# Input products over all 128 rows, layer-two turns as transposes, and a sweep of paired 64-column matmuls only

**Profiler page.** The page is one execution under the profiler, slowest core; times in us unless marked ns, Lnnn a source line. Parts: engine busy times, 40 slices in busy tenths (PEclk is TensorE's granted clock), DMA queues, the critical chain, the costliest instruction groups (busy, mean ns, idle before and its releaser), DMA issues.

```text
span 1005.8 us, 8506 instructions
## 1 busy us (share of the span) xinstructions
PE 985.9 (98%) x3768; PEld 409.8 (41%) x3768; DVE 115.6 (11%) x318; ACT 60.0 (6%) x122; POOL 0.2 (0%) x4
## 2 busy tenths in 40 slices
PE   7999999999999999999999999999999999999996
PEld 7833323333333343434343343433334444333333
DVE  1200200200020020002000012000002000032233
ACT  1210100000000000000000010000000000011111
POOL 0000000000000000000000000000000000000000
PEclk9999999999999999999999999999999999999898
DMA  8889999999989969994999968999977999989991
GB/s 350 368 359 421 421 422 421 389 414 422 378 315 424 421 241 371 381 423 159 363 389 370 422 250 322 403 357 394 368 261 304 422 347 335 335 310 423 422 421 57
DMA packets 51156, 361.46 MB, mean 359 GB/s; under 512 B 5808, under 2 KB 6064, under 8 KB 7600
## 3 DMA queue, kind: packets, MB, share of 16 engines
q1 hardware_dynamic: 49968, 358.83, 89.8%
q10 hardware_dynamic: 1152, 2.10, 0.5%
HBM read 358.81 MB, written 2.10 MB: 359 GB/s over the span
## 4 chain that ended last, share of the span: by engine, by line
PE 92%; DMA 6%; DVE 1%; ACT 0%; issue 0%; SPq 0%; ACTq 0%; DVEq 0%
PE banks_ps L377 46%; PE banks_ps L364 38%; DMA slots<-adj_chunks 5%; PE banks_ps L353 4%; PE banks_ps L396 3%; PE banks_ps L393 1%; DMA slots<-xT_halves 1%; DVE mixed L571 0%; DVE g L587 0%; DVE mixed L563 0%; DVE sums L582 0%; ACT squares L470 0%; ACT agg_sb L456 0%; ACT root L473 0%; ACTq L476 0%
## 5 line engine op out<-in xcount | busy, mean ns | idle before, releaser
L377 PE MATMUL banks_ps<-slots,yzy 128*64 128x512 f32 x2320 | 514.3, 598 | 3.6 <-DMA slots<-adj_chunks 2.3
L364 PE MATMUL banks_ps<-slots,yzy 128*128 128x512 f32 x888 | 393.9, 598 | 0.5 <-DMA slots<-adj_chunks 0.5
L377 PEld LDWEIGHTS banks_ps<-slots,yzy 128*64 128x64 f32 x2320 | 164.0, 138 | 338.4 <-issue 329.7
L364 PEld LDWEIGHTS banks_ps<-slots,yzy 128*128 128x128 f32 x888 | 164.8, 190 | 220.3 <-issue 217.8
L456 ACT COPY agg_sb<-banks_ps 64x512 f32<-64x512 f32 x52 | 30.1, 579 | 789.6 <-PE banks_ps L377 774.3
L563 DVE TENSOR_TENSOR mixed<-banks_ps,dinv 128x256 f32<-128x256 f32 x36 | 15.2, 424 | 517.2 <-PE banks_ps L396 516.8
L532 DVE TENSOR_TENSOR g<-banks_ps,g 128x512 f32<-128x512 f32 x8 | 5.5, 692 | 319.2 <-PE banks_ps L393 319.2
L353 PE MATMUL banks_ps<-mixed,slots 64*128 64x192 f32 x128 | 40.3, 527 | 1.3 <-DMA slots<-xT_halves 1.3
L353 PEld LDWEIGHTS banks_ps<-mixed,slots 64*128 64x128 f32 x128 | 39.6, 333 | 1.7 <-DVE from_agg L511 1.5
L396 PEld LDWEIGHTS banks_ps<-ident,agg_sb 64*128 64x128 f32 x288 | 28.2, 197 | 17.8 <-issue 9.5
L396 PE MATMUL banks_ps<-ident,agg_sb 64*128 64x64 f32 x288 | 30.8, 289 | 3.2 <-ACT agg_sb L456 3.2
(11 more groups left out here) (48 smaller groups left out, 81.2 us busy)
## 6 DMA issues: line engine op xcount, KB each, us to landing
slots<-adj_chunks SPq DMA_DIRECT2D x340, 1024.0 KB, 10.1
slots<-xT_halves SPq DMA_DIRECT2D x4, 512.0 KB, 6.6
out<-g ACTq DMA_DIRECT2D x8, 256.0 KB, 7.3
squares<-consts SPq DMA_DIRECT2D x1, 96.0 KB, 2.0
mixed<-weights SPq DMA_DIRECT2D x1, 64.0 KB, 1.9
ident<-identity SPq DMA_DIRECT2D x1, 32.0 KB, 2.9
```

Source lines behind the costliest of these rows:

```text
L364: mm = pe.matmul(banks_ps[:, 2 * pair + a, :], yzy[:, c * CHUNK_TILES + k, a:a + 2, :].rearrange("p s d -> p (s d)"), slots[:, s, k, COLS ...
L377: mm = pe.matmul(banks_ps[column_tile, 2 * pair + a, :], stationary[:, c * CHUNK_TILES + k, :], slots[:, s, k, COLS * a:COLS * a + COLS], ...
```

**Timings so far.**

| | us |
|---|---|
| median of the timed executions | 1005.35 |
| the timed executions | 1006.11, 1005.35, 1003.64 |
| span of the profiled execution | 1005.8 |
| TensorE matmul busy | 985.9 (98%) |
| of it the 64-column matmuls of the sweep, line 377 | 514.3 |
| of it the 128-column matmuls of the sweep, line 364 | 393.9 |
| of it the input products, line 353 | 40.3 |
| of it the turns of layer two, line 396, and of layer one, line 393 | 30.8 and 13.7 |
| TensorE weight load busy | 409.8 (41%) |
| VectorE busy | 115.6 (11%) |
| ScalarE busy | 60.0 (6%) |
| HBM read | 358.81 MB, 359 GB/s over the span |

**Task.**

```python
def _layernorm(x, axis=-1, eps=1e-05):
    m = jnp.mean(x, axis=axis, keepdims=True)
    v = jnp.var(x, axis=axis, keepdims=True)
    return (x - m) / jnp.sqrt(v + eps)

def _L0_gnn_ref(x, adj, weight):
    agg = adj @ x
    return agg @ weight

def _L1_gnn_ref(g_data, g_adj, W):
    n = g_adj.shape[0]
    a = g_adj + jnp.eye(n, dtype=g_adj.dtype)
    deg = a.sum(axis=1)
    dinv = jnp.where(deg > 0, deg ** (-0.5), 0.0)
    a_norm = dinv[:, None] * a * dinv[None, :]
    out = a_norm @ g_data
    out = out @ W
    return out
...
x = _layernorm(x + _L0_gnn_ref(x, adj, L0_gnn_weight), axis=-1)
x = _layernorm(x + _L1_gnn_ref(x, adj, L1_gnn_W), axis=-1)
```

**Change tried.** The block-diagonal `from_x` takes both 64-row halves of xT in one matmul, whose 384 output columns are y, g and z of one tile of each half; before, each tile had a matmul of its own on 64 rows. `yzy` becomes `y` and `z`, and the copy of y that followed z is gone. A use by both layers is eight 64-column matmuls, layer one first; the sums of layer one and of layer two have a PSUM bank each, which both column halves write. One copy takes a finished sum to SBUF. A turn of layer two is four transposes of 128x128 in place of eight matmuls on 64 rows. There are 19 slots.

```diff
--- before.py
+++ after.py
@@ -46,7 +46,7 @@
 EPS = 1e-5
 TINY = 1.1754944e-38
 CHUNK_TILES = 2
-SLOTS = 17
+SLOTS = 19
 X_SLOTS = 2
 PAIRS = 3
 TURN_LAG = 2
@@ -55,7 +55,7 @@
 X_LOADS = 4
 COLS = 512
 BLOCK = 2 * COLS
-GROUP = 4
+GROUP = 2
 
 
 def again_in(b, blocks):
@@ -210,7 +210,7 @@
     BT = BLOCK // P
     HT = BT // 2
     CHUNKS = TILES // CHUNK_TILES
-    GROUPS = TILES // GROUP
+    GROUPS = TILES // 2 // GROUP
     assert 2 * D == P and n_chunks == CHUNKS * BLOCKS
 
     plan = make_plan(BLOCKS, CHUNKS // BLOCKS)
@@ -234,12 +234,11 @@
         slots = sb("slots", [P, SLOTS, CHUNK_TILES, BLOCK])
 
         xT = slots[:, SLOTS - X_SLOTS:SLOTS].rearrange("p s k i -> p (s k i)")
-        ident = sb("ident", [P, D])
+        ident = sb("ident", [P, P])
         from_agg = sb("from_agg", [P, 2 * D])
 
-        yzy = sb("yzy", [P, TILES, 3, D])
-        y, y_again = yzy[:, :, 0, :], yzy[:, :, 2, :]
-        z = yzy[:, :, 1, :]
+        y = sb("y", [P, TILES, D])
+        z = sb("z", [P, TILES, D])
 
         g = sb("g", [P, TILES, D])
         dinv = sb("dinv", [P, TILES])
@@ -249,8 +248,9 @@
 
 
         early = mixed[:].rearrange("p t d -> p (t d)")
-        w_sb, w1c, from_x = early[:, 0:2 * D], early[:, 2 * D:3 * D], early[:, 3 * D:6 * D]
-        c_sb = squares[:].rearrange("p t d -> p (t d)")[:, 0:3 * D]
+        w_sb, from_x = early[:, 0:2 * D], early[:, 2 * D:8 * D]
+        early_too = squares[:].rearrange("p t d -> p (t d)")
+        c_sb, w1c = early_too[:, 0:3 * D], early_too[:, 3 * D:4 * D]
         sums = sb("sums", [P, BT])
         stat = sb("stat", [P, 2 * BT])
         root = sb("root", [P, 2 * BT])
@@ -269,11 +269,12 @@
 
         fold_ps = banks_ps[:, 0]
 
-        x_ps = banks_ps[:, 2 * PAIRS - 2:].rearrange("p (g b) (k c) -> p g (b k) c", g=2, k=2)
+        x_ps = banks_ps[:, 2 * PAIRS - 2:, 0:6 * D].rearrange(
+            "p (g k) (a s d) -> p g s a k d", g=2, a=2, s=3)
 
         turn_ps = banks_ps[:, 2 * PAIRS:]
         tiles_ps = turn_ps.rearrange("p a (q c) -> p (a q) c", c=P)
-        rows_ps = [turn_ps[:, a, 0:HT * D].rearrange("p (q d) -> p q d", d=D) for a in range(2)]
+        rows_ps = turn_ps[:, 0].rearrange("p (q a d) -> p a q d", a=2, d=D)
 
         weights_loaded = sem("weights_loaded")
         x_loaded = [sem(f"x_loaded{i}") for i in range(X_LOADS)]
@@ -282,11 +283,11 @@
         folds_done = sem("folds_done")
         folds_copied = sem("folds_copied")
         consts_copied = sem("consts_copied")
+        from_x_zero = sem("from_x_zero")
         y_ones = sem("y_ones")
         eps_set = sem("eps_set")
         x_products = sem("x_products")
         x_copied = [sem(f"x_copied_by_{e}") for e in ("scalar", "vector")]
-        y_doubled = sem("y_doubled")
         agg_copied = sem("agg_copied")
         halves_turned = sem("halves_turned")
         rows_read = sem("rows_read")
@@ -302,9 +303,13 @@
         out_stored = sem("out_stored")
         dve_step = sem("dve_step")
 
-        def half_of(layer, a):
-
-            return slice(0, D) if (layer == 1) == (a == 0) else slice(D, P)
+        def in_halves(tensor, q):
+
+            return tensor.rearrange("p (a t) d -> p a t d", a=2)[:, :, q * GROUP:(q + 1) * GROUP]
+
+        def half(a):
+
+            return slice(D * a, D * a + D)
 
         block = ctx.enter_context(nc.Block())
 
@@ -344,37 +349,25 @@
             pe.wait_ge(folds_copied, 2)
             pe.wait_ge(consts_copied, 1)
             for q in range(GROUPS):
-                if q % (GROUPS // 2) % (GROUPS // 2 // X_LOADS) == 0:
-                    pe.wait_ge(x_loaded[q % (GROUPS // 2) // (GROUPS // 2 // X_LOADS)], 16)
+                if q % (GROUPS // X_LOADS) == 0:
+                    pe.wait_ge(x_loaded[q // (GROUPS // X_LOADS)], 16)
                 if q >= 2:
                     pe.wait_ge(x_copied[q % 2], q // 2)
                 for k in range(GROUP):
-                    a, col = divmod((q * GROUP + k) * P, N // 2)
-                    mm = pe.matmul(x_ps[:, q % 2, k, 0:3 * D], xT[D * a:D * a + D, col:col + P],
-                                   from_x[D * a:D * a + D, :], start=True, stop=True)
+                    col = (q * GROUP + k) * P
+                    mm = pe.matmul(banks_ps[:, 2 * PAIRS - 2 + q % 2 * GROUP + k, 0:6 * D],
+                                   xT[:, col:col + P], from_x, start=True, stop=True)
                 mm.then_inc(x_products, 1)
             for reader in x_copied:
                 pe.wait_ge(reader, GROUPS // 2)
             pe.wait_ge(y_ones, 1)
 
-            def add_both(pair, s, c, first):
-
-                for k in range(CHUNK_TILES):
-                    for a in range(2):
-                        mm = pe.matmul(banks_ps[:, 2 * pair + a, :],
-                                       yzy[:, c * CHUNK_TILES + k, a:a + 2, :].rearrange(
-                                           "p s d -> p (s d)"),
-                                       slots[:, s, k, COLS * a:COLS * a + COLS],
-                                       start=first and k == 0, stop=False)
-                return mm
-
-            def add_one(layer, pair, s, c, first, last):
+            def add(layer, pair, s, c, first, last):
 
                 stationary = y if layer == 1 else z
                 for k in range(CHUNK_TILES):
                     for a in range(2):
-                        column_tile = half_of(layer, a)
-                        mm = pe.matmul(banks_ps[column_tile, 2 * pair + a, :],
+                        mm = pe.matmul(banks_ps[half(a), 2 * pair + layer - 1, :],
                                        stationary[:, c * CHUNK_TILES + k, :],
                                        slots[:, s, k, COLS * a:COLS * a + COLS],
                                        start=first and k == 0, stop=last and k == CHUNK_TILES - 1)
@@ -382,19 +375,20 @@
 
             def turn(layer, n):
 
+                pe.wait_ge(agg_copied, n + 1)
+                if n:
+                    pe.wait_ge(rows_read, n)
+                if layer == 2:
+                    for q in range(HT):
+                        mm = pe.transpose(turn_ps[:, 0, q * P:(q + 1) * P],
+                                          agg_sb[:, q * P:(q + 1) * P], ident[:])
+                    mm.then_inc(halves_turned, 2)
+                    return
                 for a in range(2):
-                    pe.wait_ge(agg_copied, 2 * n + a + 1)
-                    if n and a == 0:
-                        pe.wait_ge(rows_read, n)
-                    half = half_of(layer, a)
                     for q in range(HT):
-                        part = agg_sb[half, q * P:(q + 1) * P]
-                        if layer == 1:
-                            mm = pe.matmul(tiles_ps[:, a * HT + q, :], part, from_agg[half, :],
-                                           start=True, stop=True)
-                        else:
-                            mm = pe.matmul(rows_ps[a][:, q, :], part, ident[half, :],
-                                           start=True, stop=True)
+                        mm = pe.matmul(tiles_ps[:, a * HT + q, :],
+                                       agg_sb[half(a), q * P:(q + 1) * P], from_agg[half(a), :],
+                                       start=True, stop=True)
                     mm.then_inc(halves_turned, 1)
 
             n_use = n_turn = n_loaded = z_known = 0
@@ -407,16 +401,12 @@
                         n_loaded += 1
                     for layers, pair, first, last, copied in parts[n_use]:
                         if 2 in layers and c * CHUNK_TILES // BT == z_known:
-                            if z_known == 0:
-                                pe.wait_ge(y_doubled, 1)
                             z_known += 1
                             pe.wait_ge(z_ready, z_known)
                         if copied:
-                            pe.wait_ge(agg_copied, 2 * copied)
-                        if len(layers) == 2:
-                            mm = add_both(pair, s, c, first)
-                        else:
-                            mm = add_one(layers[0], pair, s, c, first, last)
+                            pe.wait_ge(agg_copied, copied)
+                        for layer in layers:
+                            mm = add(layer, pair, s, c, first, last)
                     mm.then_inc(chunk_used, 1)
                     n_use += 1
                 elif step[0] == "turn":
@@ -427,34 +417,32 @@
         def _(act):
 
             act.wait_ge(weights_loaded, 48)
-            nc.scalar.copy(from_x[:, D:2 * D], cent)
-            nc.scalar.copy(from_agg[:, 2 * D - 1:2 * D], ident[:, D - 1:D])
+            act.wait_ge(from_x_zero, 1)
+            for a in range(2):
+                nc.scalar.copy(from_x[half(a), (3 * a + 1) * D:(3 * a + 2) * D],
+                               cent[half(a)])
+                nc.scalar.copy(from_agg[half(a), 2 * D - 1:2 * D],
+                               ident[half(a), D * a + D - 1:D * a + D])
```

(38 more changed lines are left out.)

**Predicted.** Loads bound the kernel until 180.48 us, TensorE after that. 1005.35 - 8 (start) - 11 (sweep) - 13 (layer-two turns) - 1 (last turn and copy) = about 972 us, 8 times in 10 between 960 and 990.

**Effect.** Faster: a run takes 3.5% less time than it did.

The changed kernel took 970.51 us (median of 4 executions, 968.56 to 971.25); the kernel before took 1005.64 us beside it. The ratio is 0.965, 95% interval 0.9632 to 0.9667: 35 us less, against 33 forecast. The profiled execution's span is 969.5 us.

The account below looks back on a forecast made before the run.

Parts of the forecast that it names:

- The sweep: Matmuls over the chunks: wide costs the same as two narrow pairs, but 36 there-and-back shape changes at 0.3 us save 11 us.
- The layer-two turns: 17 turns of 1.53 us get four full-row transposes for eight half-row matmuls, taking 13 us off.
- about half stays: In turns of layer two, about half of each turn's 1.53 us remains after the change, 13 us off.
- The start: Until 180.48 us loads bind; from faster input products only the loads' missed time returns, 7 us, with more slots 8 us.
- the two more slots: At the start, two slots more for loads bring a little over the 7 us of missed load time, 8 us together.
- Input products in about 22 us if the pace rises: At the kernel's start, half as many full-row products, twice as wide, take about 22 us, or 40 if pace stays.
- The last turn and the single copy: At the end of the chain, the last turn and the one copy ahead of it take 1 us off.
- The way to the other side: Both column tiles writing one PSUM bank hold pairs up 5%: sweep grows 44 us, about 1016 us; slower given 0.04.

**Why the prediction was right.**

The kernel got 35 us faster (1005.64 to 970.51 us) because TensorE, whose work is 85% of the chain of the changed kernel, lost three pieces of work from its path: 12.9 us of changes between 128-column and 64-column matmuls, 15 us of layer-two turns, and 16 us of input products, of which only 6 shorten the kernel, since the loads are the bound there.

- **The sweep: 11 us forecast, 12.9 found.** The step was that a 128-column matmul costs what two narrow pairs cost, and that only the change from one shape to the other costs something, about 0.3 us there and back. With the sweep alone made narrow, column halves still in different banks and y and z in one tile, the kernel took 990.6 us, 15 less. Its trace has 12.9 us less sweep up to the eleventh layer-two turn, and 71 changes were gone: 0.18 us each. With the changes raised to 203 the sweep grew by 22.7 us, 0.17 us for each added one. The step holds and its size was a little low: 0.15 us a change had been read from the rows.
- **The layer-two turns: 13 us forecast for 17 of them, about 14.6 found.** The step "about half stays" mis-sized its term: 0.59 of 1.53 us stays. Fourteen turns run without a wait ahead of or behind them on the chain and save 0.94 us each, 13.2 in all; two that stand among waits for VectorE and ScalarE save 1.0 together (12.9 us in place of 13.9 from the eleventh turn to the sweep behind the thirteenth), and the seventeenth saves 0.45. With the eight half-row matmuls put back alone the kernel took 985.6 us, 15 more. Four ordinary full-row matmuls in place of the transposes gave 1.09 us a turn and 979.4 us; so four matmuls on all rows for eight on half of them take off 0.44 us, and the transpose another 0.50. A transpose stands as one record, a float32 matmul as two, and the forecast reckoned with the halved count of instructions alone. The Trainium skill, "TensorE: Matmul & The Clock Gate", Terms, calls the transpose mode 4 times faster for FP32; the whole turn got 1.85 times faster here (1.09 to 0.59).
- **The start: 8 us forecast, 6 found.** The step was that the loads bind until 180 us, so of the 16 us that the products lose only the DMA engines' missed time comes back. With the products alone changed the sweep began 17 us sooner, the last long wait for a load ended 6.5 us sooner, and the kernel took 997.2 us, 8 less. Most of the rest turned into waits: in the changed kernel 11.2 us on loads in place of 2.8. A reading of the products as being on the path in full would have promised 16. Of the 2 us too many, 1 was for the two more slots: with 17 of them the changed kernel took 969.8 us, the same.
- **Input products in about 22 us if the pace rises: 24.4 found.** In the changed kernel the records follow each other every 0.64 us for most of the first 4.6 us and about every 0.35 us later, where groups also wait up to 0.5 us for VectorE's copies. The 22 us came from a sweep pace of 0.221 us a record, read from a piece whose first pairs were slow; later pieces give 0.215. None of this had an effect on the time, since the loads were the bound.
- **The last turn and the single copy: 1 us forecast, 0.4 found, all of it the turn's.** The last turn stands on the chain with 0.67 us, and with 1.12 both with the half-row turns put back and with the products alone changed. From its start to the end the three take 7.8, 8.2 and 8.2 us. The second has one copy ahead of the turn and the third has two, so the single copy gives nothing. In both kernels with half-row turns VectorE starts on the first half while TensorE makes the second; in the changed kernel it gets both at once. That is why the seventeenth and the last turn save 0.45 us each and not 0.94.
- **The way to the other side, two column halves that hold each other up in one bank,** did not come about: 120 narrow records took 25.90 us with one bank and with two.

The terms missed by +2, +1.6, -2 and -0.6 us. They sum to 34 us found, 33 forecast: misses of both signs partly cancel, and that the total came out nearer than its terms is luck. The runs of single parts sum to 15.0 + 8.4 + 15.1 = 38.5 us, 3.4 more than the whole. The excess isn't in the parts: up to the end of the eleventh layer-two turn they take off 12.9 + 6.5 + 10.3 = 29.7 us, and the whole change takes off 29.4. It is behind that turn, where executions differ by 2 to 3 us (last section).

**What to carry to other kernels.**

Read a piece of the chain with two lengths, so that a slope (what a matmul costs) and an intercept (what a change costs) come apart: equal slopes said that wide and narrow matmuls are worth the same (0.43 us for a wide record and for a pair of narrow ones), and the intercept carried 13 us. Before pricing a faster first stage, ask what feeds the next one: where loads bind, only the time in which the load queue stood still comes back. For turning float32 data over, a transpose of the full 128 rows took less time than float32 matmuls of the same shape with the identity (0.59 us in place of 1.09 for four).

**What the runs showed of the hardware.**

**Changing between 128-column and 64-column matmuls cost 0.17 to 0.18 us each time,** at equal throughput. In the kernel before, 16 more wide records cost 13.93 - 7.06 = 6.87 us:

```profile
189.30 7.06 PE banks_ps L364 x16
...
239.39 13.93 PE banks_ps L364 x32
```

and 56 more narrow ones 25.90 - 13.88 = 12.02 us, so 32 narrow ones 6.87.

**Input products on 64 rows ran at about half pace for all of their 40 us, on 128 rows for most of 4.6 us.** Weight loads of the products after, start us and us:

```profile
10.65 0.34 PEld L358 LDWEIGHTS banks_ps<-mixed,slots 128*128 128x128 f32 x1 [0.30 <-issue]
11.29 0.34 PEld L358 LDWEIGHTS banks_ps<-mixed,slots 128*128 128x128 f32 x1 [0.30 <-issue]
11.93 1.30 PEld L358 LDWEIGHTS banks_ps<-mixed,slots 128*128 128x128 f32 x4 [0.30 <-issue]
```

They are 0.64 us apart, and then four take 1.30 together. In the kernel before 192 columns took 0.315 us a record for 40 us, and the first narrow pairs of its sweep still came 0.85 us apart for 2.6 us, then 0.43; in the changed kernel they came 0.43 us apart almost at once. The granted clock of the rows reads 1.00 through all of this, so it doesn't show it; only the spacing does. The Trainium skill, "TensorE: Matmul & The Clock Gate", Part 1, gives the two levels 1.2 and 2.4 GHz, and under "Seeing it yourself" says that clock events of a trace have been observed to be unreliable. A step by a factor near two would fit that, but that the clock made this half pace no row of these runs shows.

**A wait near the end can cost more than its length.** In the last 80 us a turn waits for ScalarE, and 64 narrow records behind it take

```profile
903.25 15.54 PE L370 MATMUL banks_ps<-slots,z 128*64 128x512 f32 x64
...
919.31 13.95 PE L370 MATMUL banks_ps<-slots,z 128*64 128x512 f32 x64
```

in the changed kernel; the same piece took 16.47 us in the kernel before and 13.95 with the products alone changed or with 17 slots. In the kernel before and in the changed one the granted clock falls there (the figure ahead of the DMA share): before

```profile
930.00:950.00 20.00, 18.43 (x80) 7.30 (x80) 4.82 (x14) 3.45 (x7) 0.00 (x0) 0.83 1.02 424
```

and after

```profile
903.00:919.00 16.00, 16.00 (x70) 5.10 (x68) 3.92 (x12) 1.72 (x4) 0.00 (x0) 0.89 1.02 422
```

TensorE had stood still for 1.6 and 2.2 us just ahead of these. In the two executions in which the piece took 13.95 us the clock over it reads 1.00. With like waits of 1.6 to 2.2 us the piece lost 0 to 2.5 us from one execution to another, so differences of 2 to 3 us between two executions of these kernels need not belong to an edit.
